# Clearing a scratch tensor in 13 parts, values' products behind the shifted scores, and heads in alternate order

### Which function is being tuned?

```python
x = x + tanh(g_xattn[0]) * xattn(layernorm(x), ctx_1024, ctx_1024, W_qkv, b_qkv, W_out, b_out)
x = x + tanh(g_ffn[0]) * moe(layernorm(x), Wg, W1, b1, W2, b2)

def xattn(query, key, value, ...):          # x, ctx: (32, 128, 128) f32; 16 heads of 8
    q, k, v = the three thirds of (t @ W_qkv + b_qkv), by heads
    attn = softmax(einsum('bhnd,bhsd->bhns', q, k) * 8 ** -0.5, axis=-1)
    return merged_heads(einsum('bhns,bhsd->bhnd', attn, v)) @ W_out + b_out

def moe(x, Wg, W1, b1, W2, b2):             # 4096 tokens, E = 8 experts, F = 512
    gates = softmax(tokens @ Wg); idx = argmax(gates)        # top 1
    loc = place of the token among those of its expert; kept if loc < C = 512
    y = relu(x @ W1[idx] + b1[idx]) @ W2[idx] + b2[idx]
    return gate * y for kept tokens, 0 for the others
```

### Which lines change?

The clearing of `rec_dram` (4096 rows of 258 values) goes from eight transfers of 512 rows, one in each of steps 1 to 8, to 13: three of 512 rows that ScalarE issues as soon as the first loads have landed, and ten of 256 rows that GpSimd issues in steps 0 to 9. On TensorE both halves of the values' products stand right behind the shifted scores of their step. On ScalarE the copy of the output, `oraw`, moves from the start of the next step to behind the last exponential of the same step, and the copy of the maxima moves behind the second exponential. Heads are placed in the two halves of the partitions by turns (even, odd) and not first eight, last eight, so that one division writes all heads where there were two.

```diff
--- before.py
+++ after.py
@@ -177,7 +177,7 @@
         x1_out = [sem(f"x1_out{i}") for i in range(3)]
         sent = [sem(f"sent{i}") for i in range(3)]
         p_cT, p_xT, p_q, p_k, p_v = sem("p_cT"), sem("p_xT"), sem("p_q"), sem("p_k"), sem("p_v")
-        g_zero = sem("g_zero")
+        g_zero, s_first = sem("g_zero"), sem("s_first")
         g_vals, a_pad, v_pad, g_pad = sem("g_vals"), sem("a_pad"), sem("v_pad"), sem("g_pad")
         p_back, a_O = sem("p_back"), sem("a_O")
         p_S, p_m, p_T, p_O, p_oT, p_at = sem("p_S"), sem("p_m"), sem("p_T"), sem("p_O"), sem("p_oT"), sem("p_at")
@@ -270,13 +270,23 @@
             ops.tensor_tensor(parts[side][p][:, 2, :], rest[side][:], parts[side][p][:, 1, :],
                               ALU.subtract).then_inc((q_split, k_split)[side], 1)
 
-        ZEROED = 8
+        FIRST_ROWS, NEXT_ROWS = 4 * P, 2 * P
+        FIRST_ZEROED = 3
+        ZEROED = FIRST_ZEROED + (T - FIRST_ZEROED * FIRST_ROWS) // NEXT_ROWS
 
         def zeros_sent(p):
 
-            return 16 * len(range(p, ZEROED, 3))
+            return 16 * len([i for i in range(FIRST_ZEROED, ZEROED) if i % 3 == p])
 
         ROUTE = 4
+
+        def zero_records(eng, i):
+
+            rows = FIRST_ROWS if i < FIRST_ZEROED else NEXT_ROWS
+            at = min(i, FIRST_ZEROED) * FIRST_ROWS + max(i - FIRST_ZEROED, 0) * NEXT_ROWS
+            eng.dma_start(rec_dram[at:at + rows, :].rearrange("(p a) c -> p a c", p=P),
+                          zeros[:].unsqueeze(1).broadcast_to([P, rows // P, REC])).then_inc(
+                              s_first if i < FIRST_ZEROED else sent[i % 3], 16)
 
         def out_tile(e, h, i):
             if e == E - 1 and i == 1:
@@ -298,9 +308,8 @@
             sp.dma_start(wqkv[:], w_qkv).then_inc(s_wqkv, 16)
             for i in range(2):
                 for a in range(2):
-                    at = i * D + a * HALF
                     sp.dma_start(bqk[a * HALF:(a + 1) * HALF, i:i + 1],
-                                 b_qkv[at:at + HALF].rearrange("(h d o) -> d h o", d=HD, o=1),
+                                 b_qkv[i * D:(i + 1) * D].rearrange("(h a d o) -> a d h o", a=2, d=HD, o=1)[a],
                                  allow_slow_non_contiguous=True).then_inc(s_bias, 16)
             sp.dma_start(gains[:, 0:1], g_xattn.rearrange("(a n) -> a n", a=1).broadcast_to([P, 1])).then_inc(s_gain, 16)
             sp.dma_start(gains[:, 1:2], g_ffn.rearrange("(a n) -> a n", a=1).broadcast_to([P, 1])).then_inc(s_gain, 16)
@@ -526,6 +535,9 @@
                     scores(c, 0)
                 if is_batch(c - 2):
                     shifted(c - 2, 0)
+                if is_batch(c - 3):
+                    values(c - 3, 0, 0)
+                    values(c - 3, 0, 1)
                 if is_batch(c - 1):
                     bank_free(pe, "m", c - 1)
                     pe.wait_ge(v_red, 4 * c)
@@ -536,9 +548,6 @@
                     bank_free(pe, "at", c - 5)
                     pe.wait_ge(a_oT, c - 4)
                     nc.tensor.matmul(X[:, 0, 0:DE], onT[(c - 5) % 2][:], wout_g[:], start=True, stop=True).then_inc(p_at, 1)
-                if is_batch(c - 3):
-                    values(c - 3, 0, 0)
-                    values(c - 3, 0, 1)
                 if is_batch(c - 4):
                     bank_free(pe, "back", c - 4)
                     pe.wait_ge(a_O, c - 3)
@@ -549,11 +558,11 @@
                     scores(c, 1)
                 if is_batch(c - 2):
                     shifted(c - 2, 1)
-                for t in at_q[2]:
-                    group_task(t[0], t[1])
                 if is_batch(c - 3):
                     values(c - 3, 1, 0)
                     values(c - 3, 1, 1)
+                for t in at_q[2]:
+                    group_task(t[0], t[1])
                 for t in at_q[3]:
                     group_task(t[0], t[1])
                 if is_batch(c - 4):
@@ -691,7 +700,7 @@
                     act.wait_ge(p_O, GB * (G - 2) + GB)
                 for a in range(2):
                     to = vals[G % 2][:, :, a * HH:(a + 1) * HH, a * (HV // 2):a * (HV // 2) + HD]
-                    val = X[:, 1, :].rearrange("p (k h d) -> p k h d", k=GB, d=HD)[:, :, a * HH:(a + 1) * HH, :]
+                    val = X[:, 1, :].rearrange("p (k h a d) -> p k h a d", k=GB, a=2, d=HD)[:, :, :, a, :]
                     mm = nc.scalar.activation(to, val, ACT.Copy)
                 mm.then_inc(a_v, 1)
 
@@ -704,22 +713,16 @@
 
             def step(c):
                 j, g = c % GB, c // GB
-                if is_batch(c - 4):
-                    n = c - 4
-                    act.wait_ge(p_O, n + 1)
-                    if n >= 2:
-                        act.wait_ge(p_back, n - 1)
-                    nc.scalar.activation(oraw[n % 2][:], o_out, ACT.Copy).then_inc(a_O, 1)
                 if is_batch(c - 2):
                     exps(c - 2, 0, 0)
+                if is_batch(c - 2):
+                    exps(c - 2, 0, 1)
                 if is_batch(c - 1):
                     n = c - 1
                     act.wait_ge(p_m, n + 1)
                     if n >= 2:
                         act.wait_ge(m_in[n % 2], 32 * (n // 2))
                     nc.scalar.activation(mrow[n % 2][:, 0, :], m_out, ACT.Copy).then_inc(a_m, 1)
-                if is_batch(c - 2):
-                    exps(c - 2, 0, 1)
                 if j == (2 if g + 2 else 1) and is_group(g + 2):
                     H = g + 2
                     act.wait_ge(p_cT, H + 1)
@@ -746,6 +749,12 @@
                 if is_batch(c - 2):
                     exps(c - 2, 1, 0)
                     exps(c - 2, 1, 1)
+                if is_batch(c - 3):
+                    n = c - 3
+                    act.wait_ge(p_O, n + 1)
+                    if n >= 2:
+                        act.wait_ge(p_back, n - 1)
+                    nc.scalar.activation(oraw[n % 2][:], o_out, ACT.Copy).then_inc(a_O, 1)
                 if j == 2 and is_group(g + 2):
                     H = g + 2
                     act.wait_ge(p_xT, H + 1)
@@ -776,6 +785,12 @@
                     nc.scalar.activation(lexp[:], ldif[:], ACT.Exp).then_inc(a_lexp, 1)
 
             nc.scalar.memzero(qp[0][:]).then_inc(a_pad, 1)
+            act.wait_ge(s_zero, 1)
+            act.wait_ge(x_in[0], 16)
+            act.wait_ge(c_in[0], 16)
+            act.wait_ge(s_cst, 16)
+            for i in range(FIRST_ZEROED):
+                zero_records(act, i)
             run_steps(step)
 
             def normed2(ks):
@@ -839,21 +854,18 @@
                 V.tensor_tensor(mrow[n % 2][:, 1, :], m_out, mrow[n % 2][:, 0, :], ALU.subtract).then_inc(v_m, 1)
 
             def normalise(n, G):
-                o = back_out.rearrange("p (h a v) -> p a h v", a=2, v=HV // 2)
+                o = back_out.rearrange("p (h v) -> p h v", v=HV // 2)
                 dve.wait_ge(p_back, n + 1)
                 if n >= 1:
                     dve.wait_ge(v_on, n)
-                V.reciprocal(rl[:].rearrange("p (a h) -> p a h", a=2), o[:, :, :, HD]).then_inc(v_rl, 1)
+                V.reciprocal(rl[:], o[:, :, HD]).then_inc(v_rl, 1)
                 dve.wait_ge(v_rl, n + 1)
                 if n >= 2:
                     dve.wait_ge(p_oT, n - 1)
                 if G is not None:
                     moments2_ready(G)
-                for a in range(2):
-                    mm = V.tensor_tensor(on[n % 2][:, a * HALF:(a + 1) * HALF].rearrange("p (h d) -> p h d", d=HD),
-                                         o[:, a, :, 0:HD],
-                                         rl[:, a * HH:(a + 1) * HH].unsqueeze(2).broadcast_to([P, HH, HD]), ALU.mult)
-                mm.then_inc(v_on, 1)
+                V.tensor_tensor(on[n % 2][:].rearrange("p (h d) -> p h d", d=HD), o[:, :, 0:HD],
+                                rl[:].unsqueeze(2).broadcast_to([P, HEADS, HD]), ALU.mult).then_inc(v_on, 1)
 
             def residual(n):
                 dve.wait_ge(p_at, n + 1)
@@ -1012,9 +1024,9 @@
             def weights():
                 dve.wait_ge(s_wqkv, 16)
                 V.tensor_copy(wk_dh[:].rearrange("p (a d h) -> p a d h", a=2, d=HD),
-                              wqkv[:, D:2 * D].rearrange("p (a h d) -> p a d h", a=2, d=HD))
+                              wqkv[:, D:2 * D].rearrange("p (h a d) -> p a d h", a=2, d=HD))
                 V.tensor_copy(wq_dh[:].rearrange("p (a d h) -> p a d h", a=2, d=HD),
-                              wqkv[:, 0:D].rearrange("p (a h d) -> p a d h", a=2, d=HD)).then_inc(s_vset, 1)
+                              wqkv[:, 0:D].rearrange("p (h a d) -> p a d h", a=2, d=HD)).then_inc(s_vset, 1)
 
             def step(c):
                 j, g = c % GB, c // GB
@@ -1218,6 +1230,7 @@
                     if G == 0:
                         for q in range(3):
                             pool.wait_ge(sent[q], zeros_sent(q))
+                        pool.wait_ge(s_first, 16 * FIRST_ZEROED)
                     pool.wait_ge(g_xn2, G + 1)
```

(9 more changed lines are left out.)

### Where does the old version spend its time?

One profiled execution on the slowest core, in us unless ns is written; L12 is line 12 of the kernel. 1 busy time (PEld: TensorE's weight loads), 2 busy tenths in 40 slices (PEclk: granted clock), 3 DMA queues, 4 the chain that ended last, 5 costly groups with the idle time before them and its releaser, 6 DMA issues.

```text
span 308.0 us, 8184 instructions
## 1 busy us (share of the span) xinstructions
PE 249.1 (81%) x2907; PEld 167.2 (54%) x2907; DVE 198.7 (64%) x663; ACT 155.0 (50%) x375; POOL 182.2 (59%) x246
## 2 busy tenths in 40 slices
PE   1748688869989998989989698893668999999870
PEld 1325446535756756757657476562323677777560
DVE  4676737537989989898888988853401545556340
ACT  4543647646777777976876556670202322222100
POOL 6626907802964897978979928257430055555751
PEclk9998959877999999999999979997597999999975
DMA  4653853970580752735425421157124255554310
GB/s 115 185 148 92 234 159 83 287 189 1 149 234 8 208 157 72 220 114 140 128 86 162 133 74 38 39 165 155 63 85 133 68 163 169 178 173 127 116 36 15
DMA packets 50920, 39.27 MB, mean 127 GB/s; under 512 B 9698, under 2 KB 47223, under 8 KB 50880
## 3 DMA queue, kind: packets, MB, share of 16 engines
q1 hardware_dynamic: 47168, 28.67, 34.3%
q0 software_dynamic: 3712, 10.07, 10.0%
HBM read 13.72 MB, written 12.65 MB: 86 GB/s over the span
## 4 chain that ended last, share of the span: by engine, by line
PE 48%; DVE 12%; issue 11%; ACT 8%; SPq 8%; DMA 7%; POOL 3%; POOLq 1%; another core or an unknown queue 0%; ACTq 0%; DVEq 0%
PE X L634 9%; DVE negm L833 5%; PE TS L618 5%; PE O L513 5%; DMA qp<-mrow 4%; PE M L546 4%; SPq L347 4%; PE S L482 4%; PE TS L497 3%; PE O L618 2%; ACT prob L703 2%; SPq L358 2%; PE M L618 2%; PE X L441 2%; PE X L454 2%
## 5 line engine op out<-in xcount | busy, mean ns | idle before, releaser
L703 ACT ACTIVATE prob<-TS 128x512 f32<-128x512 f32 x128 | 72.2, 590 | 43.6 <-PE TS L497 41.9
L833 DVE TENSOR_REDUCE negm<-S 128x4 f32<-128x512 f32 x128 | 81.7, 681 | 10.0 <-PE S L482 9.6
L513 PE MATMUL O<-prob,vals 128*32 128x128 f32 x1024 | 43.1, 288 | 0.8 <-ACT oraw L712 0.8
L1313 POOL DMA_INDIRECT out_dram<-fin,tok x32 | 31.4, 981 | 18.6 <-issue 13.7
L1224 POOL DMA_INDIRECT rec_dram<-rec,slot x32 | 32.1, 1004 | 8.2 <-issue 5.6
L497 PE MATMUL TS<-qp,kp 64*128 64x128 bf16 x512 | 29.6, 225 | 7.9 <-DMA qp<-mrow 7.7
L482 PE MATMUL S<-kp,qp 62*128 62x128 bf16 x512 | 32.5, 227 | 2.1 <-DVE negm L833 2.0
L513 PEld LDWEIGHTS O<-prob,vals 128*32 128x32 f32 x1024 | 25.1, 112 | 14.3 <-ACT prob L703 6.3
L267 POOL TENSOR_TENSOR rest_k<-full_k,parts_k 128x512 f32<-128x512 f32 x7 | 8.0, 1147 | 41.1 <-ACT parts_k L674 41.1
L804 ACT ACTIVATE qp<-TS,b_act 128x512 f32<-128x512 f32 x16 | 10.9, 686 | 40.7 <-PE TS L618 24.8
L634 PE MATMUL X<-w2s,qp 128*128 128x128 f32 x240 | 29.0, 280 | 2.1 <-issue 2.1
(11 more groups left out here) (170 smaller groups left out, 494.3 us busy)
## 6 DMA issues: line engine op xcount, KB each, us to landing
kp<-parts_k SPq DMA_DIRECT2D x48, 128.0 KB
qp<-parts_q SPq DMA_DIRECT2D x48, 128.0 KB
rec_dram<-zeros POOLq DMA_DIRECT2D x8, 516.0 KB
xr<-rec_dram SPq DMA_DIRECT2D x8, 260.0 KB
x_sb<-in_x_dram SPq DMA_DIRECT2D x8, 256.0 KB, 4.0
c_sb<-in_ctx_dram SPq DMA_DIRECT2D x8, 256.0 KB, 3.3
out_dram<-rec SPq DMA_DIRECT2D x8, 256.0 KB, 3.1
w1s<-in_L_ffn_W_dram SPq DMA_DIRECT2D x8, 256.0 KB
```

What stands on the lines that cost most here:

```text
L513: mm = nc.tensor.matmul(o_out[i * HV:(i + 1) * HV, u * L:(u + 1) * L], vals[G % 2][:, k, h, :], prob[n % 2][:, h * L:(h + 1) * L], start=( ...
L703: nc.scalar.activation(prob[n % 2][:, first:first + 4 * L], TS[:, a, :], ACT.Exp).then_inc(a_exp, 1)
L833: V.tensor_reduce(negm[n % 2][:, first:first + 4], S[:, a, :].rearrange("p (h k) -> p h k", k=L), AX.X, ALU.max, negate=True).then_inc(v_r ...
L1313: G_.indirect_dma_start(out_rows, bass.IndirectOffsetOnAxis(tok[p][:, t:t + 1], 0), fin[p][:, t, :], None, bounds_check=T - 1, oob_is_err= ...
```

### How long did it take before?

| | |
|---|---|
| median of 3 runs | 309.96 us (309.33 to 311.5) |
| profiled execution, its own time | 309.95 us |
| its span | 308.0 us |
| mean granted TensorE clock | 0.922 |
| busy: PE, PEld, DVE, ACT, POOL | 249.1, 167.2, 198.7, 155.0, 182.2 us |
| moved by DMA | 39.27 MB, mean 127 GB/s |
| chain of waits, by engine | PE 48%, DVE 12%, issue 11%, ACT 8%, SyncE's queue 8%, DMA 7% |

### What was expected?

The prediction took TensorE as the busiest engine in attention, with extra idle time early, beside the clearing. Its sum was 309.96 - 4 (clearing) + 1 (start) - 2 (orders) = about 305 us, range 299.5 to 309.5.

### What happened to the run time?

Run time went up by 3.2%.

| | before | after |
|---|---|---|
| median of ten runs each | 310.15 us (308.67 to 317.49) | 322.66 us (317.54 to 329.66) |
| profiled execution, its own time | 309.95 us | 320.94 us |
| its span | 308.0 us | 319.1 us |
| mean granted TensorE clock | 0.922 | 0.918 |
| busy: PE, DVE, ACT | 249.1, 198.7, 155.0 us | 249.1, 196.9, 157.6 us |

The ratio is 1.0325, 95% interval 1.0266 to 1.0385: slower. (It is taken from undisturbed runs alone; the medians are of all runs.) TensorE's busy time is the same, 249.1 us, in a span that is 11.1 us longer.

The account below looks back on a forecast made before the run.

Parts of the forecast that it names:

- 4 us from less clearing beside the early steps: Early attention: moving 1.5 of 4.1 MB of clearing earlier and halving the remaining pieces gives 4 us of early excess back.
- 1 us lost at the start: Before attention: the early clearing competes with the first loads and the first packing, costing 1 us.
- 2 us from the new orders: Over the 32 attention steps: values' products run earlier and fill waits, maxima's copy slightly later; 2 us gained.
- the copy of the maxima was to come about 0.2 us later: ScalarE, each step: a second exponential (0.60 us) ahead, but no longer the 0.38 us output copy; about 0.2 us later.
- the values' products were to fill waits: TensorE, each step: 0.65 us of products ahead of the maxima's transposition fill waits for the reduction and M bank.
- The rival that the prediction named: Shifted scores wait for late maxima, 0.2 us more in 32 steps, no early relief: about 316 us; slower 0.12.
- The early excess: First twelve batch steps of attention, 71.0 us against 63.0 later: some 8 us more idle time on TensorE.
- The single division: One division for all heads: a small saving off the chain.

### Why was the prediction wrong?

The prediction was 305 us, 4 us from less clearing beside the early steps, 1 us lost at the start and 2 us from the new orders; the kernel became 3.25% slower, 1.0325 times the time before (1.0266 to 1.0385).

**The cause is the new order of the work, not the clearing.** With the orders on TensorE and ScalarE put back and all else changed, the kernel took 308.5 us, 1.0005 times the time before; with the clearing alone put back it still took 320.6 us, 1.0389 times.

**The step that failed is the gain of 2 us from the new orders: the copy of the maxima was to come about 0.2 us later, and the values' products were to fill waits.** The delay was right in size, 0.21 us at the end of a group. What failed is the rest: at the end of a group TensorE waits for that copy, and the values' products fill no wait there but delay the query projection. The forecast was read from the first step of a group, and there ScalarE has room: it waits 1.24 us for TensorE (the bracket) just before the copies begin.

```profile
101.46 0.28 ACT L766 ACTIVATE onT<-M 128x128 f32<-128x128 f32 x1 [1.24 <-PE M L562]
```

The orders matter at the end of a group, where ScalarE also copies and splits the projected queries and keys. There two chains became longer:

- The output copy now precedes the query's copy on ScalarE, and the values' products (0.57 us) precede the query projection on TensorE. The copies for queries and keys, and behind them the copy `onT` that empties bank M, come later, and the transposition of the maxima waits. With this pair as the only change of order the kernel took 313.3 us, 1.02 times the time before (1.0066 to 1.0334), and TensorE idled 8.5 us ahead of the transposition, where it had been 5.0 us with all orders put back. The two parts of the pair were not timed apart; with the projections ahead of the values' products again, and the other new orders kept, the kernel took 327.5 us, as ScalarE then waits for the values before it copies the query.
- The copy of the maxima stands behind two exponentials: 0.97 us between `onT` and that copy, against an output copy and one exponential, 0.27 + 0.49 us, before. With this as the only change of order the kernel took 313.8 us, 1.0196 times the time before (1.0102 to 1.029).

What this does to bank M can be read as the time from one turning of the output to the next in the last step of a group: 5.24 us before the change, 5.23 with both orders put back, 5.7 with either of these changes alone, 6.02 with all of them (one of the three ends read took 6.24).

Together they are worse for TensorE's waits than either. The idle time ahead of the turning of the output and of the transposition was 9.9 us in sum before the change (5.5 and 4.4), 11.8 with the pair alone, 11.6 with the late copy of the maxima alone, and 19.8 with all orders changed (15.8 and 4.0): 9.9 us more, in a span that became 11.1 us longer. A likely reason, which no run shows by itself: the values' products of the first half of the step have already run, so nothing but the 0.4 us output projection is left to fill the time until bank M is free.

**At two ends of groups, slow work followed the idle time.** Behind an end of a group in which TensorE was busy for 1.93 of 3.5 us, its granted clock was 0.50, that is 1.2 GHz, for 6.5 us; before the change the same steps ran at 1.00. Behind the next end, with the same 1.93 of 3.5 us, the clock stayed at 1.00, so what decides it is not shown. Behind the end before, the work from the gate logits (the router's products) to the next turning of the output took 6.39 us (100.10 to 106.49) without idle time in it, against 4.65 us before the change (99.05 to 103.70), though 0.65 us of values' products had moved out of it: some 2.4 us for one such stretch. The Trainium skill, page "TensorE: Matmul & The Clock Gate", section "Part 1: The HAM clock gate", says that the clock has a half and a full state and that activity releases the throttle; the trace agrees on the two states, with 0.50 and 1.00 in these stretches.

The twelve steps behind step 12, where the clearing is over, went from 62.8 to 71.3 us, by the gate logits. Some 4.4 us of that is TensorE busy for longer (62.76 us for 58.41), the rest idle time. Neither change of order does this alone: in the execution that was profiled these twelve steps took 64.2 us with the pair and 62.7 us with the late copy of the maxima, at a clock of 1.00. So most of the 2% that each costs by itself lies elsewhere, and where is not shown. Nor is what the clock adds to the whole loss: TensorE's busy time over the whole span is 249.1 us before and after.

**The rival that the prediction named was near, but at another place.** It had the shifted scores wait for late maxima in every step, for 316 us. The maxima did come late, but the shifted scores waited less over the run (3.9 us, 7.9 before); it was the turning of the output that waited, since it shares bank M with the maxima.

**The clearing was judged too favourably in sum.** Its early part costs 3.2 us at the start and not 1: the first gate logits come at 30.15 us instead of 26.94, and at 26.62 with the clearing put back. What it gives back in the early steps was of the expected size, 73.7 us for twelve steps with the clearing put back against 70.0, and that cancels the loss. With the orders put back, one execution shows both larger: 5.6 us lost at the start, and 61.6 us for the twelve steps against 72.1 before the change; over all its executions nothing is gained or lost that can be measured (1.0005, 0.9951 to 1.006). The early excess had been put at some 8 us of idle time, the difference in length of the two stretches; their idle time differs by 7.2 us (11.8 and 4.6). The single division took 0.29 us for 0.36, off the chain, as expected.

### What carries over to other kernels?

When several small results share one buffer, list its whole round (who fills it, who empties it, what each of these engines does first) at the step where those engines are busiest, not at a typical one: a copy put behind one more exponential cost 2% here. Work moved forward to fill one wait is missing at the next; ask what then covers that. Two delays that each cost 2% can meet in one round, so test them alone and together. Moving a wait into an engine's in-order list also ties everything behind it to the producer, as the output copy did with the query's.

### What was not expected of the hardware?

Three clearing transfers of 516 KB, issued from 5.25 us on, came with much longer unrelated loads: the 4 KB load of the gate's weights took 8.51 us on the chain, where the list of transfers of the kernel before has 3.2 us to landing for it, as has that of the changed kernel with the clearing alone put back. And idle time of under 2 us at the end of a group was followed by some 6.5 us at half clock at two group ends (at 99 and 123 us), but not at a third (at 146 us), though TensorE was busy for the same 1.93 of 3.5 us there as at the second. The kernel with the clearing put back shows the same at the same three ends.
